# Left projection of a graph attention layer in fp32: the summed dimension outermost, and a longer warm-up of TensorE

**Profile.** One profiled execution on the slowest core, in us unless ns is written; L12 is line 12 of the kernel. 1 busy time (PEld: TensorE's weight loads), 2 busy tenths in 40 slices (PEclk: granted clock), 3 DMA queues, 4 the chain that ended last, 5 costly groups with the idle time before them and its releaser, 6 DMA issues. The chain is left out here.

```text
span 201.3 us, 2831 instructions; the slowest of 8 cores (198.1 to 201.3 us)
## 1 busy us (share of the span) xinstructions
PE 185.6 (92%) x1078; PEld 108.1 (54%) x1078; DVE 153.7 (76%) x286; ACT 60.4 (30%) x99; POOL 83.9 (42%) x105
## 2 busy tenths in 40 slices
PE   5599999999999999999999999989999995997990
PEld 4378844444444499646554645545565652443480
DVE  0454778768782239997999799899989999999343
ACT  0200484622752213131207134051504141315320
POOL 1000096030000000222796486377774978577811
PEclk9999999999999999999999999999999999999996
DMA  5969999700000000000000000008500001101141
GB/s 140 242 243 236 288 339 332 269 0 0 0 3 0 2 3 0 3 0 0 0 3 0 0 2 0 5 0 194 223 3 0 0 0 52 40 12 54 55 155 53
DMA packets 5709, 14.85 MB, mean 74 GB/s; under 512 B 704, under 2 KB 960, under 8 KB 5568
## 3 DMA queue, kind: packets, MB, share of 16 engines
q1 hardware_dynamic: 4976, 12.59, 19.6%
q10 hardware_dynamic: 720, 2.10, 3.8%
HBM read 12.58 MB, written 2.10 MB: 73 GB/s over the span
## 5 line engine op out<-in xcount | busy, mean ns | idle before, releaser
L573 PE MATMUL banks<-xT,low_l 128*128 128x256 f32 (+1 forms) x96 | 31.7, 491 | 2.8 <-DMA xT<-xT 2.8
L573 PEld LDWEIGHTS banks<-xT,low_l 128*128 128x128 f32 x96 | 20.0, 213 | 13.2 <-issue 9.1
L469 PE MATMUL banks<-zg 128*128 128x128 f16 (+3 forms) x216 | 25.0, 272 | 0.0
L469 PE MATMUL banks<-zl 128*128 128x128 f16 (+3 forms) x216 | 24.9, 272 | 0.0
L545 PE MATMUL banks<-vo,wg 128*128 128x512 f16 (+1 forms) x120 | 21.9, 336 | 1.3 <-issue 1.3
L431 PE MATMUL banks<-wvo,xs 128*128 128x512 f16 x96 | 22.5, 379 | 0.1
L545 PE MATMUL banks<-vo,wl 128*128 128x512 f16 x96 | 22.0, 379 | 0.0
L431 PE MATMUL banks<-xs,wg 128*128 128x512 f16 x96 | 21.0, 379 | 0.0
L469 PEld LDWEIGHTS banks<-zl 128*128 128x128 f16 x216 | 16.2, 98 | 8.1
L469 PEld LDWEIGHTS banks<-zg 128*128 128x128 f16 x216 | 16.4, 98 | 7.2
L1211 POOL TENSOR_TENSOR norm<-sq,half 128x8 f32<-128x8 f32 x1 | 1.7, 1666 | 40.5 <-DVE sq L930 40.5
(11 more groups left out here) (145 smaller groups left out, 303.7 us busy)
## 6 DMA issues: line engine op xcount, KB each, us to landing
mask<-adj SPq DMA_DIRECT2D x1, 4096.0 KB, 23.0
xs<-x SPq DMA_DIRECT2D x1, 2048.0 KB, 10.7
y<-xs SPq DMA_DIRECT2D x7, 256.0 KB, 2.1
xT<-xT ACTq DMA_DIRECT2D x3, 512.0 KB, 11.2
low_l<-Wl_blocks SPq DMA_DIRECT2D x4, 256.0 KB, 8.0
low_l<-Wg_blocks SPq DMA_DIRECT2D x2, 512.0 KB, 6.1
low_l<-Wv SPq DMA_DIRECT2D x2, 512.0 KB, 10.1
vo<-WoT SPq DMA_DIRECT2D x2, 512.0 KB, 13.0
```

Of the source, the lines that this page charges most:

```text
L469: last = nc.tensor.matmul(gram[k][:, place], z[k][:, l, c, tokens], z[k][:, r, c, others], start=(c == 0 and n == 0), stop=(c == DC - 1 an ...
L573: last = nc.tensor.matmul(setup_part(n, c - chunks[0], tokens), w32[WL][:, c, d * P:(d + 1) * P], x32(g, d), start=(d == 0), stop=(d == DC ...
```

**Timings so far.**

| what | value |
|---|---|
| time, median of 3 runs | 203.35 us (202.95 to 203.84) |
| the profiled execution's own time | 203.04 us |
| its span, slowest core | 201.3 us |
| spans of the 8 cores | 198.1 to 201.3 us |
| TensorE busy, share of span | 185.6 us, 92% |
| VectorE busy, share of span | 153.7 us, 76% |
| ScalarE and GpSimd busy | 60.4 and 83.9 us |

**Task.**

```python
z_l = einsum('bnd,ed->bne', h, W_lang)          # the left projection
z_g = einsum('bnd,ed->bne', h, W_grav)
v   = einsum('bnd,ed->bne', h, W_V)
zn  = z_l / maximum(norm(z_l), EPS)
A_l = maximum(zn @ zn.T, 0) * not_eye
d2  = maximum(sq + sq.T - 2 * z_g @ z_g.T, 0)   # sq: squared norms of z_g
A_g = exp(-d2 / (2 * sigma * sigma)) * not_eye
K   = w_l * row_stochastic(A_l * adj) + (1 - w_l) * row_stochastic(A_g * adj)
x   = layernorm(x + (K @ v) @ W_O.T)
```

**Change tried.** The left projection goes over the input chunks d outermost: when chunk d of W_lang^T (now laid out by input chunk) and chunk d of the first 512 tokens of x have landed, its four products into the four output banks are issued, each 512 columns wide; the second 512 tokens follow in the same way. The transfers of x are four of one chunk and two of two chunks, in place of the five by token groups. The transposes that spread the maxima of W_lang, x and W_grav are placed inside the projection, and the tops and scale of W_grav are found earlier in VectorE's order. ScalarE splits the second half's x in turn with the first four results, and the first half's x after jobs 4 to 7; it splits W_grav after job 3 rather than 5. The G jobs take the second half of the tokens first. The warm-up is 28 transposes of the identity in place of 12.

```diff
-WARM_UP = 12
+WARM_UP = 28
...
-    groups = [slice(0, BANK // 2), slice(BANK // 2, BANK), slice(BANK, N)]
-    x_pieces = [(0, 0, 2), (0, 2, 4), (1, 0, 4), (2, 0, 2), (2, 2, 4)]
+    x_pieces = [(0, c, c + 1) for c in range(DC)] + [(1, c, c + 2) for c in range(0, DC, 2)]
...
-    raw_jobs = [("raw", (L, range(c, c + BANK // width(g)), groups[g]))
-                for g in range(GROUPS) for c in range(0, DC, BANK // width(g))]
-    split_jobs = [("z", (G, range(c, c + 1), halves[h])) for h in range(HALVES) for c in range(DC)]
+    setup_jobs = [("raw", (L, c, h)) for h in range(HALVES) for c in range(DC)]
+    setup_jobs += [("z", (G, c, h)) for h in (1, 0) for c in range(DC)] + [("wvo", i) for i in range(DC)]
...
-    top_after = {1: "l", 2: "x", 5: "g", 11: "vo"}
-    w_top_after = {1: (WG,), 8: (WV,), 9: (WO,)}
-    scale_after = {5: ("g", WG, WG + 1), 11: ("vo", WV, WO + 1)}
-    hi_after = {5: pieces_of[WG], 11: pieces_of[WV], 12: pieces_of[WO]}
+    top_after = {11: "vo"}
+    w_top_after = {8: (WV,), 9: (WO,)}
+    scale_after = {11: ("vo", WV, WO + 1)}
+    hi_after = {3: pieces_of[WG], 11: pieces_of[WV], 12: pieces_of[WO]}
...
-                sp.dma_start(w32[WL][:, c, :], Wl_blocks[c].rearrange("p d e -> p (d e)")).then_inc(wl_loaded[c], DMA)
+                sp.dma_start(w32[WL][:, c, :], WlT[c * P:(c + 1) * P, :]).then_inc(wl_loaded[c], DMA)
...
+            def left_half(h):
+                for d in range(DC):
+                    if h == 0:
+                        pe.wait_ge(wl_loaded[d], DMA)
+                        pe.wait_ge(x_loaded[d], DMA)
+                    elif d % 2 == 0:
+                        pe.wait_ge(x_loaded[DC + d // 2], DMA)
+                    for c in range(DC):
+                        n = h * DC + c
+                        if d == 0 and n >= SETUP_BANKS:
+                            bank_free(n - SETUP_BANKS)
+                        last = nc.tensor.matmul(setup_bank(n), w32[WL][:, d, c * P:(c + 1) * P], xT32[:, h, d, :],
+                                                start=(d == 0), stop=(d == DC - 1))
+                        if d == DC - 1:
+                            last.then_inc(proj_ready, 1)
+                        if (h, d, c) == (0, DC - 2, 1):
+                            spread_top("l")
+                        if (h, d, c) == (0, DC - 1, 1):
+                            spread_top("x")
+                        if (h, d, c) == (1, DC - 2, 0):
+                            spread_top("g")
...
+            for h in range(HALVES):
+                left_half(h)
...
             dve.wait_ge(scale_ready, scales["x"])
-            for c in range(DC):
-                split_x(c)
+            for n in range(DC):
+                split_x(n)
+                z_lo(n, setup_jobs[n][1])
+                if n == 1:
+                    w_top_half(WG, 0)
+                if n == 2:
+                    link(w_top_half(WG, 1))
+                    highest(wmax[:, WG:WG + 1], wpart[:, WG % 3, 0:2])
+            w_scale("g", WG, WG + 1)
+            for piece in pieces_of[WG]:
+                split_w(piece)
```

More of the change, by code:

```diff
@@ L46, with program @@
 WL, WG, WV, WO, WVO = range(5)
-def program(nc, x, xT, adj, Wl_blocks, Wg_blocks, Wv, WoT, gate_logit, log_sigma, y):
+def program(nc, x, xT, adj, WlT, Wg_blocks, Wv, WoT, gate_logit, log_sigma, y):
     N, D = x.shape
@@ L63, in program @@
     HALF = NT // 2
-    groups = [slice(0, BANK // 2), slice(BANK // 2, BANK), slice(BANK, N)]
-    GROUPS = len(groups)
-    LATE = 2
     halves = [slice(h * BANK, (h + 1) * BANK) for h in range(HALVES)]
-    x_pieces = [(0, 0, 2), (0, 2, 4), (1, 0, 4), (2, 0, 2), (2, 2, 4)]
-    def pieces_with(g, c):
-        return next(n for n, (group, c0, c1) in enumerate(x_pieces) if group == g and c0 <= c < c1)
+    x_pieces = [(0, c, c + 1) for c in range(DC)] + [(1, c, c + 2) for c in range(0, DC, 2)]
     w_pieces = [(n, c, c + 2) for n in (WG, WV, WO) for c in range(0, DC, 2)]
@@ L80, in program @@
     pieces_of = [[p for p, piece in enumerate(w_pieces) if piece[0] == n] for n in range(5)]
-    def width(g):
-        return groups[g].stop - groups[g].start
-    raw_jobs = [("raw", (L, range(c, c + BANK // width(g)), groups[g]))
-                for g in range(GROUPS) for c in range(0, DC, BANK // width(g))]
-    split_jobs = [("z", (G, range(c, c + 1), halves[h])) for h in range(HALVES) for c in range(DC)]
-    setup_jobs = raw_jobs + split_jobs + [("wvo", i) for i in range(DC)]
+    setup_jobs = [("raw", (L, c, h)) for h in range(HALVES) for c in range(DC)]
+    setup_jobs += [("z", (G, c, h)) for h in (1, 0) for c in range(DC)] + [("wvo", i) for i in range(DC)]
     SETUP = len(setup_jobs)
[L91 to L94, removed]
+    RAW = 2 * DC
+    G_FROM = 2 * DC
+    ZS = 4 * DC
     def zs_to(n):
@@ L162, in program @@
         ident = sb("ident", [P, P])
-        xT32 = sb("xT32", [P, HALVES * DC * BANK])
+        xT32 = sb("xT32", [P, HALVES, DC, BANK])
         xs = sb("xs", [P, 2, DC, N], F16)
@@ L277, in program @@
         rows = flat(xs, "p h c n -> p (h c n)").bitcast(F32).rearrange("p (t d) -> p t d", t=NT)
-        low_g_first = xT32[:].rearrange("p (s q) -> p s q", q=P)
+        low_g_first = flat(xT32, "p h c n -> p (h c n)").rearrange("p (s q) -> p s q", q=P)
         low_blocks = [(low_l[:, 0:HALF * NT, :], low_l[:, HALF * NT:, :]), (low_g_first, low_g_late[:])]
@@ L338, in kt_part @@
             return kt[i % KT_SLOTS][:, part, columns, :]
[L341 to L354, removed]
         last_in_bank = [max(n for n in range(SETUP) if n % SETUP_BANKS == b) for b in range(SETUP_BANKS)]
@@ L359, in setup_bank, with z_part @@
             return banks[:, n % SETUP_BANKS, :]
[L361 to L369, removed]
+        def z_part(k, part, c, h):
+            return z[k][:, part, c, halves[h]]
         def top_ps(column):
@@ L477, in diagonal @@
                     if k == G and t == NT - 2:
-                        spread_top("wvo", maxima_of["wvo"])
+                        spread_top("wvo")
                     cols = slice(t * P, (t + 1) * P)
@@ L562, in out_row @@
                         out_product(i, last_out[part][:, 0:D // 2], halves_of_d[part])
[L564 to L586, removed]
@@ L588, in spread_top @@
-            def spread_top(name, maxima):
+            def left_half(h):
[19 more added lines that the diff above has]
+                            spread_top("g")
@@ new lines, in z_job @@
+            def z_job(n, k, c, h):
+                x_half = h if n == G_FROM + DC else None
+                w_part = pieces_of[WG][c // 2] if n < G_FROM + DC else None
+                three_passes(setup_bank(n), lambda a, d: wg[:, a, c, d * P:(d + 1) * P],
+                             lambda a, d: xs[:, a, d, halves[h]], proj_ready, x_half=x_half, w_part=w_part)
+            maxima_of = {"l": wmax[:, WL:WL + 1], "x": xmax[:], "g": wmax[:, WG:WG + 1], "vo": wmax[:, WV:WO + 1],
+                         "wvo": wmax[:, WVO:WVO + 1]}
@@ L590, in spread_top @@
+            def spread_top(name):
+                maxima = maxima_of[name]
                 pe.wait_ge(top_found, tops[name])
@@ L593, in spread_top @@
                 last.then_inc(top_spread, 1)
-            maxima_of = {"l": wmax[:, WL:WL + 1], "x": xmax[:], "g": wmax[:, WG:WG + 1], "vo": wmax[:, WV:WO + 1],
-                         "wvo": wmax[:, WVO:WVO + 1]}
             pe.wait_ge(ident_ready, 1)
@@ L600, in _ @@
                 nc.tensor.transpose(row_ps[0][:, n % (BANK // P) * P:(n % (BANK // P) + 1) * P], ident[:], ident[:])
+            for h in range(HALVES):
+                left_half(h)
             for n, (what, job) in enumerate(setup_jobs):
-                if n >= SETUP_BANKS:
-                    bank_free(n - SETUP_BANKS)
+                if n < G_FROM:
+                    continue
+                bank_free(n - SETUP_BANKS)
                 if what == "wvo":
@@ L610, in _ @@
                                  lambda a, c: wo_s[:, a, c, :], proj_ready)
-                elif what == "raw":
-                    raw_job(n, *job[1:])
                 else:
@@ L615, in _ @@
                 if n in top_after:
-                    spread_top(top_after[n], maxima_of[top_after[n]])
+                    spread_top(top_after[n])
             pe.wait_ge(proj_drained, ZS)
@@ L652, in _ @@
         def _(act):
[L653 to L656, removed]
+            for n, (h, c0, c1) in enumerate(x_pieces):
+                nc.scalar.dma_start(xT32[:, h, c0:c1, :], xT[h, :, c0:c1, :]).then_inc(x_loaded[n], DMA)
             def split_x(h, c):
                 scale = sx[:] if h == 1 else 1.0
-                nc.scalar.activation(xs_half(HI, h, c), x32_half(h, c), ACT.Identity, scale=scale).then_inc(x_hi[h], 1)
+                nc.scalar.activation(xs[:, HI, c, halves[h]], xT32[:, h, c, :], ACT.Identity,
+                                     scale=scale).then_inc(x_hi[h], 1)
             def split_w(piece):
@@ L668, in z_hi @@
```

(68 more changed lines are left out.)

**Effect.** New time over old: 1.1125, so slower.

| | before | after |
|---|---|---|
| time, median of 4 executions | 203.15 us (202.64 to 203.84) | 226.05 us (225.71 to 226.25) |
| ratio after / before | | 1.1125, 95% interval 1.1065 to 1.1184 |
| span of the profiled execution, slowest core | 201.3 us | 224.4 us |
| TensorE busy | 185.6 us | 211.7 us |
| VectorE busy | 153.7 us | 154.8 us |

The changed kernel is 11% slower. VectorE's busy time is nearly the same; TensorE's is 26 us longer for the same products.

The account below looks back on a forecast made before the run. The prediction took TensorE to bound the kernel from its first weights to the end of the setup. From 203.35 us it took 4 us for the earlier projection end and added 0.5 us of waiting: 199.8 us, range 198.0 to 202.3.

Parts of the forecast that it names:

- the full pace seen in the trace of before: Left projection: 16 instructions of 512 columns in 7.03 us, so half takes 13.7 us and the whole 27.3 us.
- should neither wait nor fall back: Left projection: four products per pair last 3.4 us, as long as a pair takes to land, so TensorE stays busy.
- moved all that follows ahead as a whole: After the left projection: everything hangs on it in order, so its end 4 us earlier, near 35 us, moves the rest.
- Its only thought of the clock: Spreading transposes: VectorE and ScalarE hold TensorE 3 us at each of two, its pace drops again; 205 us.
- the chance of 0.07 for slower: Whole kernel: chance 0.07 of being slower, beside 0.82 faster by over 0.5% and 0.11 within 0.5%.
- that slow entry: Start of left projection: half-speed pace, 28 instructions in 8.61 us that would have needed 6.1 us.
- the first pair: Start of left projection: first pair of input chunks lands near 7 us, when the 28 warm-up transposes end.
- VectorE kept up: Spreading transposes: VectorE's maxima must keep up, with at most 0.5 us of waiting at those for x and W_grav.
- the 0.5 us of the sum: Transposes for x and W_grav: TensorE waits for VectorE's maxima, at most 0.5 us, added to the time.
- begin near 7 us: Left projection: starts near 7 us, then 27.3 us of products and 1 us of transposes, ending near 35 us.
- the loss at the start, 5.5 us: Left projection before: 5.5 us above 27.3, about 1 us spreading transposes, the rest waits for x and W and half-speed pace.
- the 3.5 us of the sum: Whole kernel: net gain, 4 us from the earlier end of the left projection less 0.5 us of waiting for maxima.

**Why the prediction was wrong.**

**What slowed the kernel.** The granted TensorE clock falls to 0.81 on nearly every pair of cores some 5 us after the first product of the left projection, and stays there from 13 to 174 us. Two runs that each make half of the change show that it takes both halves to bring the fall nearly always: with the new order and the old warm-up of 12 transposes no pair of cores fell on 40 and the kernel took 203.2 us; with the old order and 28 transposes 2 of 16 pairs fell, and the kernel took 202.0 to 202.1 us where none did, 226.25 and 226.55 us where one did; with both, 14 of 16 fell and it took 226.05 us. One fallen pair is enough, since the slowest core sets the time. In the changed kernel itself, cores that fell took 223.0 to 224.5 us and cores that did not took 197.6 to 199.0 us in the same two executions, so the fall is the whole loss, about 25 us.

**The step that failed.** The prediction took the full pace seen in the trace of before (16 instructions of 512 columns in 7.03 us) as given for all products once TensorE was fast, held that it "should neither wait nor fall back", and moved all that follows ahead as a whole. In its place the clock fell to 0.81 at 12.5 to 13.3 us on all eight profiled cores; 22 of these instructions took 11.73 us where full pace is 9.61 us. Its only thought of the clock was that it might be too low for want of work. That work which sets in at full clock early could bring the clock down was in no term of the sum and in no rival. The range of 198.0 to 202.3 us and the chance of 0.07 for slower rest on that step.

**What brings the fall.** In the kernel before on nearly every core, and with the new order alone on every one, the first products ran at half pace for a while, because 12 transposes were over before the clock rose, and the clock never fell by pairs. The longer warm-up removes just that slow entry, which the prediction counted as pure loss. Full clock at the first product is not enough: the old order at full pace without waits, behind 64 transposes, fell on 3 of 42 pairs. Idle time ahead of the products is not it: with 44 transposes, and no gap on seven of eight cores, 15 of 16 pairs fell. And once past the entry the same products were safe on every core: with the new order and 12 transposes, 22 instructions in 9.61 us, at a clock of 1.00.

What makes the entry dangerous is not shown. Two accounts are left. By one it is how steeply the work sets in: with four transposes behind each of the first eight products, and the full clock throughout, none of 16 pairs fell, on the same chip where with 44 transposes and no thinning 15 of 16 did. By the other it is how early the plain products run at full clock without a break: where they did from 7.5 to 9.4 us, 29 of 32 pairs fell; from 9.9 to 11.6 us (three kernels with 64 transposes), 15 of 96; from 10.8 to 13.7 us (new order, 12 transposes), none of 40; and with the thinned start they come only at 17.6 us or later. No run varies one of the two alone, and these counts come from several chips. The old order behind 28 transposes, where each pair had a core that still waited early, fell on 2 of 16. What an early moment would change no run tests.

The Trainium skill, in "TensorE: Matmul & The Clock Gate", Part 1 (under "Seeing it yourself"), describes a peak-current limiter that takes a die to 13/16 of 2.4 GHz once three of its four cores run dense matmuls, and holds it while the load lasts. The level agrees with this trace, 0.81. The holding agrees in part: it lasted 162 us, but ended between 174 and 176 us while fp16 products of 512 columns ran on without a wait. The rest differs, and the measurement decides: here the fall goes by pairs of cores, with two cores of a die at a mean of 0.86 beside two at 1.00, and the kernel before, whose TensorE is busy 92 to 93% of the span on all eight cores, had no mean clock under 0.97 in 37 of 39 executions. Its other two, with a whole die at 0.82 to 0.85, are nearer to what the page describes. That the limiter is what acted here is argued from the level, not shown.

**Steps that held, up to the fall.** The warm-up does bring TensorE to full pace before the first pair is used: in the changed kernel the first instructions come 0.43 us apart, and on the slowest core the transposes end at 6.7 us where about 7 was predicted. TensorE did not wait between the pairs of chunks either (20 instructions in one stretch of 9.76 us). VectorE kept up: on the slowed cores the weight load of x's spreading transpose waited 0.33 us for the maximum. The slow TensorE made that easy, so the run with the new order and 12 transposes is the fairer one. There, at full clock, the same load waited longer:

```profile
22.14 0.13 PEld L566 LDWEIGHTS banks<-ident,xmax 128*128 128x128 f32 x1 [0.92 <-DVE xmax L776]
```

but the load runs ahead of the products, and these lost some 0.3 us by it, an estimate: eight products' instructions from 18.44 us at 0.43 us each end at 21.9 us and the next begins at 22.30 us, 0.4 us later, against 0.1 us at the transpose for W_lang. So the 0.5 us of the sum was about right.

**Terms that were mis-sized.** The projection was to begin near 7 us; it began at 7.5 to 8.3 us, because the first chunks landed later: VectorE's maximum of the first chunk of W_lang began at 6.2 to 7.4 us on the eight cores, against 4.7 to 6.6 us before, and by the profile TensorE's wait ended with the first chunk of x. And the loss at the start, 5.5 us, was read on one slow core of before; on the core that landed its data first the projection began at 5.3 us. So the gain was smaller than the 3.5 us of the sum: the four cores that kept their clock took at most 199.0 us, 2.3 us less than the slowest core before (201.3 us). With 199.0 as the slowest and the 1.7 us that lie between span and time before (203.04 - 201.3), the kernel would have taken some 200.7 us; this is an estimate from four cores in two executions, and no execution was without a fall.

**What to carry to other kernels.**

On a kernel that keeps all cores dense, a slow entry of TensorE can be worth its cost, as here, where taking it away won some 2 us where the clock held and cost 25 us where it fell: before removing half-speed products at the start, look at the granted clock of every core, in several executions, and not only at the first microseconds of one trace. Test each half of a change that touches both warm-up and first products by itself. When busy time of TensorE grows with the same instructions, compare the pace of one unchanged group (48 G-job instructions, 10.52 us and 12.78 us) before looking for waits; cores or pairs that escaped in the same execution give the size of the effect for nothing.

**What the runs showed of the hardware that was not expected.**

- The granted clock has a level of 0.81 that is entered within 6 us of the first dense fp32 products (at 12.5 to 13.3 us, products from 7.5 to 8.3 us) and left only at 174.4 to 175.3 us. At that moment TensorE was in the middle of fp16 products of 512 columns, on every core without a wait; what ended the level isn't shown. Dense work at 1.00 that has passed the entry stays at 1.00 for some 187 us.
- It is shared by pairs of cores: 0 and 1, 2 and 3, 4 and 5, 6 and 7. The whole-die loss of clock (means of 0.82 to 0.85, times of 232.4 to 233.6 us) is another and rarer event, seen in the kernel before as well.
- The granted clock column can read 1.00 at the start where the pace is half: over the 12 transposes of the identity (2.82 us, 235 ns each), and with the new order and 12 transposes on core 0 up to 13 us, where an instruction of 512 columns starts every 0.86 us or so and not every 0.43. On core 2 of the same execution the column does read 0.50 from 9 to 11 us. The pace of a known instruction is the surer reading at the start.
- 256-column products in the old order at full clock from the first are nearly safe (3 of 42 pairs), but gain nothing by themselves when the warm-up is as long as 64 transposes: ratio 1.0008.
